# Attention probabilities turned in 32x32 blocks on VectorE and carried across partitions by transfers, in one fused layer on one core

## The chip, the cores and the metric

The kernel runs on one core of a Trainium2 chip. The time is the device time of one execution in microseconds (us), the median of three runs. The profile is that of one further execution.

## The reference

One layer with three stages, on 1024 tokens of 256 numbers, all in float32. A feed-forward stage with 8 experts and top-2 routing comes first, then an attention with 16 heads, then the same feed-forward again. The change lies in the attention:

```python
q, k = cat([q_c, rope(q_r)]), cat([k_c, rope(k_r)])      # 16 heads
scores = einsum('bhqd,bhkd->bhqk', q, k) / sqrt(192)
scores = where(causal, -inf, scores)                      # upper triangle masked
probs  = softmax(scores, axis=-1)
attn   = einsum('bhqk,bhkd->bhqd', probs, v)
out    = (attn + io) @ W_o                                # io: a small second attention
```

## The kernel before

Tokens lie in 8 tiles of 128. Weights are absorbed, so that a head's keys are one latent tile `keysT` for all heads, its queries `qT` come from a small product (`query`), and its values are 64 columns wide (`values`). The 16 heads are taken as 8 pairs; `body(g)` is one pair, on every engine. Pairs 1 to 6 run in a hardware loop, pair 0 and pair 7 are written out.

A pair has 16 units. Unit u is query tile qt = u // 2 of head u % 2, with scores of 128 queries against the w = 128 (qt + 1) keys up to the diagonal, which lie in one of two PSUM buffers `S` of two banks each. Each engine takes its instructions in the order written:

- TensorE computes the scores (`scores`, lines 1053 to 1057; L1053 to L1055 are a three-term product of rounded halves, L1057 a float32 product in two passes). In the units 0 to 3 it also adds the causal mask by a bf16 product (L1064). It turns the probabilities of the unit three places earlier, 128x128 at a time, into the PSUM banks `TB` (`probs_turn`, L1072), and multiplies turned probabilities by the values into bank `C` (`pv`, L1090): group 0 holds query tiles 0 to 3, group 1 tiles 4 to 7. It also computes the next queries into bank `M` (L1016 to L1020), and turns the reciprocal sums (`sums_turn`, L1080).
- VectorE adds the mask in the units 4 to 15 (L1434), takes the row maximum (L1436), copies most turned probabilities out of `TB` into `pT` (L1404), and scales `C` into `ctxT` (`context`, L1416).
- ScalarE takes the exponential (L714), copies the queries (`copy_swapped`, L665 to L670) and the remaining turned probabilities (`probsT_drain`, by L587).
- GpSimd rotates the queries (L498 to L501), subtracts rounded halves (L508, L536, L556) and spreads the reciprocal sums (L528).
- SyncE issues the transfers from and to memory; during the pairs it has nothing to do but the reload of the expert weights (L424).

TensorE may write scores of unit u only when the exponential of unit u - 2 is done (L1116). After pair 7, TensorE turns the last three units, projects tiles 0 to 3 (`project`, L1159), does the product of group 1 and projects tiles 4 to 7. The second feed-forward follows.

## Time and profile before

| what | us |
|---|---|
| median of three runs | 503.54 (503.5 to 504.07) |
| the profiled execution | 504.1 |
| its span, first to last instruction | 502.4 |
| first feed-forward and preparation | 0 to about 101 |
| eight pairs | about 101 to 408 |
| tail of the attention, second feed-forward | about 408 to 502 |

Busy time counts the time in which at least one instruction of an engine is in flight. TensorE's matmuls overlap, so the cost of one in a dense stretch is the distance from its start to the next start, and not its own duration.

### The profile page before, as it was taken

How to read it: one execution, taken by the hardware profiler on the slowest of the kernel's cores; microseconds unless marked ns; L12 is line 12 of the kernel's file. 1: busy time of each engine (PE TensorE's matmuls, PEld its weight loads, DVE VectorE, ACT ScalarE, POOL GpSimd, SP SyncE). 2: the span in 40 equal slices, each digit the busy share in tenths (PEclk: the TensorE clock that was granted, in tenths of full speed). 3: DMA queues.
4: the chain of work that ended last, by engine and by line, in shares of the span. 5: the costliest groups of instructions: out<-in, count | busy, mean ns of one | idle time of the engine just before them, and what ended most of it. 6: DMA issues, size and time to landing. Idle time of an engine off the chain costs nothing.

```text
span 502.4 us, 8039 instructions
## 1 busy us (share of the span) xinstructions
PE 483.3 (96%) x2668; PEld 352.2 (70%) x2668; DVE 338.4 (67%) x770; ACT 252.8 (50%) x535; POOL 213.1 (42%) x183
## 2 busy tenths in 40 slices
PE   7799999998999999999999999999999989999997
PEld 7588884675675675675675675775775668688885
DVE  4999983326876776776776776776776861439886
ACT  4411026555576676666666666666666462403000
POOL 3030053576428538538538538538538117101000
PEclk9899999979999999999999999999999999999999
DMA  8923030000000000000000000000400000000001
GB/s 286 386 74 84 1 106 1 1 0 2 0 1 1 2 0 0 0 0 0 0 0 0 0 0 0 0 0 0 167 1 0 2 1 0 1 0 0 23 21 43
DMA packets 6157, 15.12 MB, mean 30 GB/s; under 512 B 1392, under 2 KB 3960, under 8 KB 5752
## 3 DMA queue, kind: packets, MB, share of 16 engines
q1 hardware_dynamic: 6136, 14.84, 8.3%
q8 instruction: 13, 0.21, 0.2%
q14 instruction: 8, 0.07, 0.0%
HBM read 13.79 MB, written 1.05 MB: 30 GB/s over the span
## 4 chain that ended last, share of the span: by engine, by line
PE 86%; DVE 9%; issue 2%; ACT 2%; DMA 1%; ACTq 0%; DVEq 0%
PE C L1090 14%; PE TB L1072 12%; PE S L810 6%; PE S L812 6%; PE S L811 6%; PE S L1159 6%; PE S L1055 5%; PE S L1054 5%; PE S L1053 5%; PE S L1057 3%; DVE negmax L1436 3%; PE TB L1080 2%; PE S L908 1%; PE S L933 1%; DVE pT L1404 1%
## 5 line engine op out<-in xcount | busy, mean ns | idle before, releaser
L714 ACT ACTIVATE probs<-S,negmax 128x256 f32<-128x256 f32 (+7 forms) x128 | 95.2, 744 | 78.0 <-DVE negmax L1436 77.0
L1404 DVE COPY pT<-TB 128x512 f32<-128x512 f32 (+3 forms) x135 | 79.6, 590 | 51.8 <-PE TB L1072 50.6
L1072 PE MATMUL TB<-ident,probs 128*128 128x128 f32 x576 | 94.0, 279 | 7.5 <-ACT probs L714 4.7
L1436 DVE TENSOR_REDUCE negmax<-S 128x1 f32<-128x256 f32 (+7 forms) x128 | 96.8, 756 | 6.1 <-PE S L1064 2.7
L1072 PEld LDWEIGHTS TB<-ident,probs 128*128 128x128 f32 x576 | 64.5, 140 | 42.9 <-issue 21.3
L1090 PE MATMUL C<-pT,values 128*64 128x512 f32 (+3 forms) x384 | 71.9, 498 | 0.0
L1277 DVE SCALAR_TENSOR_TENSOR x<-S,wts,x 128x256 f32<-128x256 f32 x128 | 61.9, 484 | 8.0 <-PE S L812 4.0
L498 POOL TENSOR_TENSOR turned<-qT,cosT 64x512 f32<-64x512 f32 x32 | 41.0, 1280 | 58.9 <-ACT swapped L670 57.7
L810 PE MATMUL S<-whi,xhi 128*128 128x512 f32 x128 | 51.9, 405 | 0.0
L812 PE MATMUL S<-whi,xlo 128*128 128x512 f32 x128 | 50.8, 397 | 0.0
L811 PE MATMUL S<-wlo,xhi 128*128 128x512 f32 x128 | 50.8, 397 | 0.0
L1053 PE MATMUL S<-k_hi,q_hi 128*128 128x512 f32 (+3 forms) x128 | 50.1, 392 | 0.0
L1434 DVE TENSOR_TENSOR S<-S,causal 128x128 f32<-128x128 f32 x96 | 28.6, 297 | 29.7 <-PE S L1055 26.1
L1090 PEld LDWEIGHTS C<-pT,values 128*64 128x64 f32 x384 | 23.5, 136 | 34.9 <-issue 30.9
L1055 PE MATMUL S<-k_hi,q_lo 128*128 128x512 f32 (+3 forms) x128 | 45.9, 358 | 0.0
L1054 PE MATMUL S<-k_lo,q_hi 128*128 128x512 f32 (+3 forms) x128 | 45.8, 358 | 0.0
L499 POOL TENSOR_TENSOR swapped<-swapped,sinT 64x512 f32<-64x512 f32 x34 | 44.8, 1317 | 0.0
L501 POOL TENSOR_TENSOR qT<-turned,swapped 64x512 f32<-64x512 f32 x32 | 40.8, 1274 | 2.5
L587 ACT COPY pT<-TB 128x128 f32<-128x128 f32 (+3 forms) x57 | 23.1, 406 | 31.8 <-PE TB L1072 31.8
L459 POOL TENSOR_TENSOR xlo<-cpT_room,xhi 128x512 fp32r<-128x512 f32 x8 | 11.3, 1425 | 59.5 <-ACT xhi L603 59.5
L528 POOL TENSOR_TENSOR rwide<-rsum,ones 128x512 f32<-128x512 f32 x16 | 16.7, 1041 | 42.8 <-DVE rsum L1409 41.7
L1057 PE MATMUL S<-keysT,qT 128*128 128x128 f32 (+2 forms) x96 | 29.8, 393 | 0.7 <-DVE ctxT L1345 0.7
(178 smaller groups left out, 792.1 us busy)
## 6 DMA issues: line engine op xcount, KB each, us to landing
wq_room<-in_expert_w SPq DMA_DIRECT2D x8, 512.0 KB, 6.1
pT<-in_W_qc SPq DMA_DIRECT2D x1, 2048.0 KB, 12.3
pT<-in_W_o SPq DMA_DIRECT2D x1, 2048.0 KB, 18.0
x<-in_x SPq DMA_DIRECT2D x4, 256.0 KB, 3.4
wq_room<-in_W_qr SPq DMA_DIRECT2D x1, 1024.0 KB, 5.9
ctxT<-in_W_idx SPq DMA_DIRECT2D x1, 1024.0 KB, 4.9
out<-x SPq DMA_DIRECT2D x3, 256.0 KB, 2.4
pT<-in_W_kc SPq DMA_DIRECT2D x1, 512.0 KB, 13.2
```

Of the source, the lines that this page charges most:

```text
L714: act.activation(probs[:, u % 4, 0:P * (qt + 1)], S[u % 2][:, 0:P * (qt + 1)], ACT.Exp, bias=negmax[:, u % 4:u % 4 + 1], accum_out=sums[:, ...
L810: pe.matmul(bank, xhi[:, k, cols], whi[:, c, k, :], start=(k == 0), stop=False)
L811: pe.matmul(bank, xhi[:, k, cols], wlo[f][:, c, k, :], start=False, stop=False)
L812: mm = pe.matmul(bank, xlo[:, k, cols], whi[:, c, k, :], start=False, stop=(k == KD - 1))
L1053: pe.matmul(s[:, c:c + n], hi, k_hi[:, c:c + n], start=True, stop=False)
L1054: pe.matmul(s[:, c:c + n], hi, k_lo[:, c:c + n], start=False, stop=False)
L1055: mm = pe.matmul(s[:, c:c + n], lo, k_hi[:, c:c + n], start=False, stop=True)
L1072: mm = pe.transpose(bank[:, k * P:(k + 1) * P], probs[:, v % 4, kt * P:(kt + 1) * P], ident[:, :])
L1090: mm = pe.matmul(C[64 * h:64 * h + 64, q0:BANK], values[:, kt, :], pT[:, h, kt, q0:BANK], start=(kt == 0), stop=(kt == kts - 1))
L1277: ins = dve.scalar_tensor_tensor(out=x[:, t, :], in0=bank[:, e * O:(e + 1) * O], scalar=wts[:, t, 2 * c + e:2 * c + e + 1], in1=x[:, t, :] ...
L1404: dve.tensor_copy(dst, src_of(bank)).then_inc(free, 1)
L1436: dve.tensor_reduce(negmax[:, u % 4:u % 4 + 1], S[u % 2][:, 0:P * (qt + 1)], AX.X, ALU.max, negate=True).then_inc(negmax_ready, 1)
```

## The change

Per pair there are now 12 units. Query tiles 0 to 3 are units 0 to 3 with both heads at once, one head in each bank of `S`; then come (4, head 0), (4, head 1), (7, 0), (7, 1), (5, 0), (5, 1), (6, 0), (6, 1). There are three buffers `S`, the third in the place of the two banks `TB`. Scores of unit u wait for the exponentials of unit u - 3. Every unit gets its mask by the bf16 product on TensorE, and L1434 is gone.

The exponential writes into one of three SBUF tiles `stage`, the 128 columns of a key tile split into four pieces of 32 that lie 832 columns apart. Two units later VectorE turns the unit in place in blocks of 32x32 (`turn_blocks`): 12 instructions a pair, with the same 9216 columns in sum as the exponentials. After each batch of four units, 16 transfers from SBUF to SBUF, issued by SyncE, move the blocks (32 partitions by 832 columns each, 3328 bytes a partition) to the partitions where they belong, in one of two tiles `pT` (`spread_keys`). That is 48 transfers a pair and 384 in all. The transfers of a batch wait until the product that read their `pT` tile two batches earlier is done. The product with the values (`weigh`) reads runs of 32 columns from `pT`; it is done for the pair before, batch 0 at unit 1, batch 1 at unit 4, batch 2 at unit 8. It has 38 matmuls a pair where `pv` had 24, over the same columns.

All four queries of pair g + 1 are computed in pair g (units 3, 5, 7, 9). `sums_turn` writes into bank `M`, which the queries use as well, and sits at the units 2 and 10. GpSimd does the same operations as before in a new order. After pair 7, TensorE does batch 0, projects tiles 0 to 3, and does the batches 1 and 2 before tiles 4 to 7. The 128x128 turns of the probabilities and both sets of copies out of `TB` are gone.

```diff
+GROUPS = ((0, 1, 2, 3), (4, 7), (5, 6))
+UNIT = [(qt, (0, 1)) for qt in GROUPS[0]] + [(qt, (h,)) for pair in GROUPS[1:] for qt in pair for h in range(2)]
+NEXT_AT = {3: (0, 0), 5: (1, 0), 7: (0, 1), 9: (1, 1)}
+SUMS_AT = {1: 2, 0: 10}
+VALUES_AT = {1: 0, 4: 1, 8: 2}
...
+            def spread_keys(g, parity, j):
+                src, dst = stage[j], pT[(parity + j) % 2]
+                for b in range(4):
+                    for s in range(4):
+                        sp.dma_start(dst[32 * s:32 * s + 32, b * SLOT:(b + 1) * SLOT],
+                                     src[32 * b:32 * b + 32, s * SLOT:(s + 1) * SLOT]).then_inc(landed[j], 16)
+            def body(g, parity):
+                first = isinstance(g, int) and g == 0
+                for j in range(BATCHES):
+                    sp.wait_ge(staged, UNITS * g + 4 * (j + 1))
+                    if j == 0 and not first:
+                        sp.wait_ge(middle_done, g)
+                    if j == 1:
+                        sp.wait_ge(c_full, cr.n if first else c_group(g - 1, 1) + 1)
+                    if j == 2:
+                        sp.wait_ge(c_full, c_group(g, 0) + 1)
+                    spread_keys(g, parity, j)
...
+            def exponential(u, h):
+                act.activation(slots(stage[j])[:, :, h, at:at + w, :].rearrange("p a k n -> p k a n"),
+                               S[u % 3][:, from_col:from_col + w * P].rearrange("p (k a n) -> p k a n", a=4, n=32), ACT.Exp,
...
-            def probs_turn(use, v, c):
-                for k in range(n):
-                    mm = pe.transpose(bank[:, k * P:(k + 1) * P], probs[:, v % 4, kt * P:(kt + 1) * P], ident[:, :])
...
+                for i, h in enumerate(heads):
+                    at = i * BANK + P * qt
+                    mm = pe.matmul(S[u % 3][:, at:at + P], identb[:, :], causal[:, :], start=False, stop=True)
...
+            def weigh(g, parity, j):
+                pe.wait_ge(landed[j], 256 * (g + 1))
+                for kt in range(max(tiles) + 1):
+                    for h in range(2):
+                        mm = pe.matmul(cols[64 * h:64 * h + 64, t0:t0 + (count - 1) * out_step + 1:out_step, :],
+                                       values[:, kt, :], blocks.rearrange("p a t n -> p t a n"),
...
+            def turn_blocks(g, u):
+                dve.wait_ge(probs_ready, EXPS * g + exps_until(u))
+                blocks = slots(stage[j])[:, :, heads[0]:heads[-1] + 1, at:at + w, :].rearrange("p a h k n -> p a h (k n)")
+                dve.transpose(out=blocks, in_=blocks).then_inc(staged, 1)
```

## Rows read from the trace of the kernel before

**Rows 1.** The page: busy share of each engine; TensorE's granted clock in 40 slices.

```profile
PE 483.3 (96%) x2668; PEld 352.2 (70%) x2668; DVE 338.4 (67%) x770; ACT 252.8 (50%) x535; POOL 213.1 (42%) x183
...
PEclk9899999979999999999999999999999999999999
```

**Rows 2.** Busy time by stretch: window, PE, PEld, DVE, ACT, POOL busy, clock, DMA.

```profile
218.00:258.00 40.00, 39.36 (x236) 27.20 (x235) 27.97 (x52) 26.49 (x61) 21.88 (x18) 1.00 0.00 0
```

**Rows 3.** TensorE in order of time, pair 3 to 4: start, duration, line, tiles, count.

```profile
229.75 1.94 PE L1090 MATMUL C<-pT,values 128*64 128x512 f32 x8
...
240.04 0.66 PE L1072 MATMUL TB<-ident,probs 128*128 128x128 f32 x4
240.45 0.48 PE L1053 MATMUL S<-k_hi,q_hi 128*128 128x512 f32 x1
...
244.30 0.87 PE L1090 MATMUL C<-pT,values 128*64 128x256 f32 x8
245.10 0.66 PE L1072 MATMUL TB<-ident,probs 128*128 128x128 f32 x4
...
259.92 0.22 PE L1064 MATMUL S<-causal,identb 128*128 128x128 bf16 x1
259.99 0.55 PE L1072 MATMUL TB<-ident,probs 128*128 128x128 f32 x3
...
267.60 1.94 PE L1090 MATMUL C<-pT,values 128*64 128x512 f32 x8
```

**Rows 4.** Groups of instructions by line (the page): count, busy us, mean ns.

```profile
L1404 DVE COPY pT<-TB 128x512 f32<-128x512 f32 (+3 forms) x135 | 79.6, 590 | 51.8 <-PE TB L1072 50.6
L1072 PE MATMUL TB<-ident,probs 128*128 128x128 f32 x576 | 94.0, 279 | 7.5 <-ACT probs L714 4.7
...
L1434 DVE TENSOR_TENSOR S<-S,causal 128x128 f32<-128x128 f32 x96 | 28.6, 297 | 29.7 <-PE S L1055 26.1
...
L587 ACT COPY pT<-TB 128x128 f32<-128x128 f32 (+3 forms) x57 | 23.1, 406 | 31.8 <-PE TB L1072 31.8
```

**Rows 5.** Groups with shapes kept apart: costs of single instructions.

```profile
L1404 DVE COPY pT<-TB 128x512 f32<-128x512 f32 x87 | 59.5, 684 | 23.9 <-PE TB L1072 22.7
...
L499 POOL TENSOR_TENSOR swapped<-swapped,sinT 64x512 f32<-64x512 f32 x34 | 44.8, 1317 | 0.0
...
L670 ACT ACTIVATE swapped<-M 32x512 f32<-32x512 f32 x32 | 18.9, 591 | 0.4
...
L714 ACT ACTIVATE probs<-S,negmax 128x1024 f32<-128x1024 f32 x16 | 17.9, 1117 | 6.7 <-DVE negmax L1436 6.3
...
L1404 DVE COPY pT<-TB 128x128 f32<-128x128 f32 x16 | 4.5, 284 | 7.7 <-PE TB L1072 7.7
```

**Rows 6.** SyncE's transfer issues in order of time: start, duration, line, tiles, count.

```profile
33.60 3.49 SPq L408 DMA_DIRECT2D wcp<-in_W_cp  x1
...
68.59 0.43 SPq L418 DMA_DIRECT2D ctxT<-in_W_iout  x1
88.31 0.75 SPq L421 DMA_DIRECT2D ctxT<-ctxT  x1
```

**Rows 7.** Transfers: KB each, median us from issue to landing.

```profile
out<-x SPq DMA_DIRECT2D x3, 256.0 KB, 2.4
...
out<-x SPq DMA_DIRECT2D x2, 128.0 KB, 1.7
```

**Rows 8.** TensorE in order of time, first pair: first scores of the pairs 0 and 1.

```profile
101.35 0.46 PE L1057 MATMUL S<-keysT,qT 128*128 128x128 f32 x2 [0.69 <-DVE ctxT L1345]
...
146.10 0.39 PE L1057 MATMUL S<-keysT,qT 128*128 128x128 f32 x2
```

**Rows 9.** TensorE in order of time, behind the last scores of pair 7.

```profile
408.21 0.49 PE L1072 MATMUL TB<-ident,probs 128*128 128x128 f32 x3
...
412.21 7.07 PE L1159 MATMUL S<-absV,ctxT 128*128 128x256 f32 x32
...
419.12 1.04 PE L1072 MATMUL TB<-ident,probs 128*128 128x128 f32 x8
...
433.17 1.09 PE L766 MATMUL TB<-ident,probs 128*128 128x128 f32 x8
```

More of the change, by code:

```diff
@@ L89, with m_count @@
 M_ORDER = [("gate", 0, 0), ("gate", 0, 1)] + [("query", h) for h in range(2)]
+M_OWN = 2
+M_TURN = [("sums", 1)] + [("query", h, half) for half in range(2) for h in range(2)] + [("sums", 0)]
+def m_count(g, key):
+    first = len(M_ORDER) + M_OWN
+    if isinstance(g, int) and g == 0:
+        return first + M_TURN[1:].index(key)
+    start = first + len(M_TURN) - 1 + (g - 1) * len(M_TURN)
+    if isinstance(g, int) and g == PAIRS - 1:
+        return start + [("sums", 1), ("sums", 0), ("last", 1)].index(key)
+    return start + M_TURN.index(key)
@@ L135, in turn_tail @@
-def turn_tail():
-    last = turn_items(PAIRS - 1)
-    seen = [0, 0]
-    for items in last.values():
-        for _, _, b, prior in items:
-            seen[b] = prior + 1
-    order = [("probsT", v, c) for v in range(UNITS - LAG, UNITS) for c in range(chunks_of(v))] \
-        + [("sumsT", 1)] + ffn_turns(1, 2)
-    out = {}
-    for i, key in enumerate(order):
-        out[key] = (i % 2, seen[i % 2])
-        seen[i % 2] += 1
-    return out
+T_TAIL = ffn_turns(1, 2)
 def build(nc, a, out):
@@ L318, in build @@
         rsum_ready, rwide_ready = sem("rsum_ready"), sem("rwide_ready")
+        staged, landed, middle_done = sem("staged"), [sem(f"landed{j}") for j in range(BATCHES)], sem("middle_done")
         out_done = sem("out_done")
@@ L730, in body @@
                         act.activation(sp_, ssc, ACT.Exp, bias=snm, accum_out=ssum).then_inc(sexp_ready, 1)
[L731 to L734 removed]
+                    if u == SUMS_AT[1] and not first:
+                        drain((M, m_full, m_free, m_count(g, ("sums", 1))), rT[:, 1, :], lambda bank: bank[:, :])
+                    if u == SUMS_AT[0]:
+                        drain((M, m_full, m_free, m_count(g, ("sums", 0))), rT[:, 0, :], lambda bank: bank[:, :])
             body(0)
@@ L1075, in sums_turn @@
[L1075 to L1093 removed]
+                        mm = pe.matmul(s[:, c:c + n], lo, k_hi[:, c:c + n], start=False, stop=(c + n < w))
@@ L1132, in body @@
-                    for kt in PV_AT[0].get(u, ()):
-                        pv(0, kt, c_group(g, 0))
-                    for item in probs_items[1:]:
-                        turn(g, *item)
-                    if queries_at(u, g):
-                        i, h, half = queries_at(u, g)
-                        if i == 2:
+                    if u in (MERGED, MERGED + 1):
+                        pe.wait_ge(qlo_ready, 2 * g + u - MERGED + 1)
+                    scores(u)
+                    if u in VALUES_AT and not first:
+                        weigh(g - 1, 1 - parity, VALUES_AT[u])
@@ L1139, in body @@
+                    if first and u in OWN_AT:
+                        query(OWN_AT[u], 1, len(M_ORDER) + OWN_AT[u])
+                    if u in NEXT_AT and not last:
+                        h, half = NEXT_AT[u]
+                        if (h, half) == (0, 0):
                             pe.wait_ge(wslo_ready, g + 2)
-                        query(rotation(g, i), h, half)
+                        query(h, half, m_count(g, ("query", h, half)))
                     if first:
@@ L1144, in body @@
                                 index_steps[name]()
-                    for item in items[u]:
-                        if item[0] != "probsT":
-                            turn(g, *item)
-            body(0)
-            with pe.Fori(1, PAIRS - 1) as g:
-                body(g)
-            body(PAIRS - 1)
+                    if u == SUMS_AT[1] and not first:
+                        sums_turn(2 * g - 1, m_count(g, ("sums", 1)))
+                    if u == SUMS_AT[0]:
+                        sums_turn(2 * g, m_count(g, ("sums", 0)))
+            body(0, 0)
+            with pe.Fori(1, PAIRS - 1, 2) as g:
+                body(g, 1)
+                body(g + 1, 0)
+            body(PAIRS - 1, 1)
             def project(t):
```

432 lines of the change are left out of this document (184 added, 248 removed).

## The prediction

> **What bounds the kernel now.** I read the page first, then the busy time by stretch, then TensorE in order of time through one pair. The page has TensorE busy for 96% of the span at its upper level of 2.4 GHz nearly throughout [rows 1]. In a stretch of 40 us inside the pairs it is busy for 39.4 us, against 28.0 on VectorE, 26.5 on ScalarE and 21.9 on GpSimd, and no transfer runs [rows 2]. So the time of a pair is the length of TensorE's own list. The same product (L1090, tiles 0 and 1) begins at 229.75 and again at 267.60: a pair takes 37.85 us [rows 3]. For the stages around it: the first pair's scores begin at 101.35 and the second's at 146.10, 44.75 us [rows 8]; six pairs of 37.85 us follow; pair 7 ends its scores at 408.21, some 35.0 us after it began; from there to the first turn of the next stage at 433.17 the tail takes 25.0 us [rows 9]. Together 331.8 us. All before 101 and after 433 is left alone by the change, but for places in SBUF and PSUM.
>
> **TensorE's list after the change, per pair.** In a dense stretch the cost is from start to start. Four turns take from 240.04 to 240.45, 0.103 us each [rows 3]; over the whole pair I take 0.106. There are 576 in all [rows 4], 72 a pair: 7.6 us go. (Their busy time of 94.0 us would say 11.7 a pair, but it counts the overlap with what follows.) The stalls behind these turns go too, some 0.7 us a pair (ScalarE and the full `TB`, [rows 4], 7.5 us in all over the turns). Twelve masks more come in; one stands 0.07 us before the next start [rows 3]: 0.8 us. The product with the values keeps its columns but is cut into 38 matmuls for 24. The first narrow ones of before, widths 256 and 128, two heads, two passes each, take 0.80 us for eight [rows 3], where the columns alone at the wide ones' rate (1.87 us for eight of 512 columns, 0.234 each) would be 0.70. So a narrow one costs some 0.02 more, and the 28 additional passes 0.3 to 0.6 us. The list is then 37.85 - 7.6 - 0.7 + 0.8 + 0.4 = 30.8 us.
>
> **Reading runs of 32 columns.** No row shows a moving operand in such pieces. From below the bound is nothing (128 bytes in a row is much for one read); a gain is excluded, since the columns are the same. From above I take every pass at twice its cost, 9 us a pair. I take nothing, since products of 512 and of 128 columns both run near one rate.
>
> **VectorE.** Its 28.0 of 40 us [rows 2] are 26.5 a pair. The copies out of `TB` (79.6 us / 8 = 10.0) and the masks (28.6 / 8 = 3.6) go [rows 4], and four maxima are merged with their neighbours, 0.6 us: 12.3 are left. A block turn isn't in the trace. The nearest row is the copy: 684 ns for 512 columns and 284 for 128, so 0.15 us and 1.04 ns a column [rows 5]. Twelve instructions with 9216 columns: 1.8 + 9.6 = 11.4 us. From below the same, since no VectorE row here is faster a column. From above each 128 columns as an instruction by itself, 72 x 0.284 = 20.4 us. I take 11.4, as the copy is one element a cycle and a turn moves the same elements. VectorE has then 23.7 us a pair, below the 30.8.
>
> The row of 284 ns is also where the Trainium skill comes in: "VectorE: DVE Perf Modes", section The three transpose paths, gives 311 ns for 128x128 in bf16. It agrees in size with the copy of 128 columns, but doesn't say what a longer one costs; if all were paid in such pieces (72 x 0.311, an estimate from that page, 22.4 us), VectorE would need 34.7 us and set the pair. That is the second rival below.
>
> **ScalarE and GpSimd.** ScalarE loses its copies out of `TB`, 23.1 / 8 = 2.9 of 25.1 us a pair [rows 2, 4]: 22.2. The exponential writes the same elements in runs of 32; 1117 ns for 1024 columns [rows 5] stands. GpSimd keeps its 20.7 us. Both are below TensorE.
>
> **Transfers.** SyncE now issues 48 a pair and waits only for VectorE and TensorE. What one costs in a row of 16 the trace doesn't show. A plain one is issued in 0.43 us; the only one from SBUF to SBUF, of small pieces, took 0.75; one behind a full queue took 3.49 [rows 6]. By bytes, 128 KB more take 0.7 us more to land [rows 7], so the 104 KB here 0.57. I take 0.5, nearest to the plain row and to the bytes: 8 us a batch and 2 us to land [rows 7], 24 us a pair on SyncE, hidden under 31. The room is bounded: batch 1 can start only after unit 7 is turned (at unit 9) and is wanted at unit 4 of the next pair, some 13.5 us of TensorE's list later; the other two have 15 us and more. So it is hidden up to 0.67 us a transfer by the 48 a pair in 32 us, and by the one batch up to 0.7.
>
> A rule that speaks against the change: the Trainium skill, "SBUF — State Buffer", section Door 1: The DMA port swizzle, says that 32 partitions reach 8 of 16 ports, measured at 189 GB/s. That makes 0.56 us a transfer (an estimate from that page), 27 us a pair: near the edge, still hidden. No transfer between SBUF quadrants is in this trace, so it is not borne out.
>
> **New waits.** TensorE waits for unit u - 3 where it waited for u - 2, and no longer for `TB`. Laying the three lists beside each other unit by unit, one wait stays: `sums_turn` at unit 10 needs bank `M`, which ScalarE frees with its third copy (3 x 0.59 us, [rows 5]) of the query of unit 9, behind the exponential. Behind it stand the scores of unit 11. I count 1.2 us for it and 0.2 for others, which gives 32.2 us a pair. Should this wait be covered, the pair is 30.8 to 31.
>
> **The stages.** First pair: 64 turns and the product of group 0 go (6.8 + 2.5 us), but TensorE waits at unit 3 for the low half of the next query weights, which GpSimd now does last: two rotations of three operations, two subtractions and this one, each about 1.3 us [rows 5], some 12 us after the second query, until about 120; then 21 us of list. 41 us. Pair 7 has no queries (4.9 us off 30.8), but VectorE keeps its 24: 27 us. Tail: batch 0 (2.5), four tiles projected (from 412.21 to 419.12 two of them, 13.8 [rows 9]), the sums (0.6), the batches 1 and 2 (6.8): 23.7. The transfers of batch 2 (two turns, 8 and 2 us) land during the projections. Sum: 41 + 6 x 32.2 + 27 + 23.7 = 284.9 for 331.8, so 46.9 us less. The profiled execution took 504.1, 0.6 above the median: 457.2, and 457 as median.
>
> **Rivals.** One us a pair is worth 7 us.
> - Dearer block turns: VectorE 12.3 + 20.4 = 32.7, with 2.5 of waits 35.2 a pair, 478. For it: the operation is unmeasured. Against: a copy of the same elements isn't paid so.
> - Transfers at 0.75 us, the row from SBUF to SBUF: 36 us of SyncE a pair, 37 with the waits, 490. For it: that row. Against: its pieces were of a few bytes.
> - The slower side: one mechanism, the serial chain of 48 transfers. From 0.81 us each (38.8 us a pair) everything is eaten up; at 1.0, with only half of the partitions' paths at work in a transfer and reads and writes meeting on them, it is 49 a pair, some 575. VectorE, ScalarE and TensorE then all wait for `landed`.
> - The values product at double cost for its short runs: 41 a pair and 9 in the tail, about 525.
> - Other waits between the three engines, the pair at 34: 470.
> - The transposes don't leave the path (TensorE waits just as long for VectorE): 503, hardly possible with 24 against 38 us.
>
> **Chances.** Forecast 0.55 (445 to 468), dearer turns 0.12, transfers at 0.75 0.12, chain of transfers above 0.81 0.09, values product 0.04, other waits 0.06, none 0.02. Faster by over 0.2% (what a measurement of this kernel can tell from no change) 0.85, within 0.02, slower 0.13. The range has to take in 478 and 490: 445 to 490 holds about 8 in 10.
>
> **What would show it.** The turns (L1072) gone and a pair in 31 to 33 us between equal products; TensorE still busy above 90% and at 2.4 GHz; block turns at about 1.2 us for 1024 columns; SyncE's issues near 0.5 us and its queue idle between batches; the wait of TensorE in front of `weigh` near zero; a short wait in front of `sums_turn` on ScalarE. It is wrong if 16 transfers take more than 11 us, if a block turn of 1024 columns takes 2 us, or if the narrow products cost more than 0.13 us a pass.

## The result, and the profile after

| | before | after |
|---|---|---|
| median, us | 503.57 | 481.06 (479.83 to 483.74, four runs) |
| ratio | 1 | 0.9558, interval 0.9516 to 0.96 |
| profiled execution, its span | 504.1, 502.4 | 479.83, 478.1 |

The change saves 22.5 us; 46.5 were forecast. The medians below leave out the few executions that fell in a slower state at a lower granted clock (two of the six of reload_pair6, one of the four of combined). The page of the changed kernel, busy shares and TensorE's clock in 40 slices of some 12 us:

```profile
PE 430.6 (90%) x2412; PEld 323.3 (68%) x2412; DVE 315.4 (66%) x603; ACT 228.6 (48%) x478; POOL 213.4 (45%) x183
...
PEclk9899999976799999999999999999999879999999
```

TensorE has fallen from 96% to 90% [rows 1], and its clock has two dents, in the slices 9 to 11 (before, slice 9 alone, [rows 1]) and in the slices 32 and 33, which is new. Where they lie in time shows the busy time by stretch (window, PE, PEld, DVE, ACT, POOL busy, granted clock, DMA share, GB/s). The windows are cut at the places from which the prediction counts its stages: the first scores of pair 0, pair 1, a pair of the loop, the first scores and the end of pair 7, the first turn of the second feed-forward.

```profile
105.84:156.75 50.91, 41.10 (x181) 30.52 (x181) 22.20 (x33) 26.33 (x57) 28.35 (x24) 0.80 0.20 47
232.28:264.36 32.08, 29.67 (x187) 21.50 (x186) 23.08 (x28) 22.33 (x52) 21.93 (x18) 1.00 0.67 158
349.11:375.60 26.49, 24.59 (x168) 17.59 (x167) 20.86 (x26) 13.18 (x33) 6.67 (x6) 1.00 0.76 203
375.60:408.69 33.09, 25.48 (x146) 18.67 (x146) 12.99 (x29) 8.51 (x12) 10.40 (x5) 0.85 0.61 147
408.69:478.10 69.41, 66.12 (x320) 55.04 (x320) 46.44 (x144) 10.25 (x16) 5.05 (x4) 1.00 0.05 16
```

Against the stages of before:

| stage | before | forecast | after |
|---|---|---|---|
| up to the first scores | 101.35 | as before | 105.84 |
| first pair | 44.75 | 41 | 50.91 |
| six pairs, each | 37.85 | 32.2 | 32.06 |
| pair 7 | 35.0 | 27 | 26.5 |
| tail | 25.0 | 23.7 | 33.1 |
| second feed-forward | 69.2 | as before | 69.4 |

The loop and pair 7 came out as forecast. The three edges together, start, first pair and tail, take 4.5 + 9.9 + 9.4 = 23.8 us more than forecast; the other stages take 1.1 us less, which makes the 22.6 us by which the profiled execution missed its 457.2. Three waits of TensorE stand in the start and the first pair, in order of time (start, duration, line, tiles, and in brackets the idle time before it and what ended it):

```profile
105.84 1.19 PE L1048 MATMUL S<-keysT,qT 128*128 128x128 f32 x4 [5.21 <-POOL qT L487]
...
128.83 0.80 PE L1015 MATMUL M<-cp_hi,ws_hi 128*128 128x512 f32 x1 [6.29 <-POOL ws_lo L494]
...
153.53 1.12 PE L1068 MATMUL M<-ident,rwide 128*128 128x128 f32 x4 [3.51 <-ACT swapped L661]
```

The first is unknown to the kernel before: its first scores waited 0.69 us [rows 8]. In the loop the same view has these:

```profile
229.88 0.50 PE L1015 MATMUL M<-cp_hi,ws_hi 128*128 128x512 f32 x1 [0.19 <-ACT rT L578]
251.13 0.66 PE L1068 MATMUL M<-ident,rwide 128*128 128x128 f32 x4 [1.26 <-ACT swapped L661]
259.59 0.66 PE L1068 MATMUL M<-ident,rwide 128*128 128x128 f32 x4 [0.95 <-POOL rwide L514]
```

The query product of 512 columns has 0.80 us in the first pair and 0.50 here, the turn of the sums (four of 128 columns) 1.12 and 0.66: the first pair runs in part at the lower level, 1.2 GHz. The busy time by stretch shows where (granted clock in the last column but two):

```profile
105.84:109.11 3.27, 3.27 (x11) 2.77 (x12) 0.42 (x1) 2.39 (x6) 0.72 (x1) 0.54 0.00 0
112.90:118.70 5.80, 5.80 (x18) 4.33 (x18) 0.92 (x2) 2.25 (x7) 2.11 (x2) 0.50 0.00 0
128.83:133.00 4.17, 4.17 (x12) 3.36 (x12) 0.00 (x0) 1.61 (x3) 0.00 (x0) 0.53 0.02 4
153.53:156.75 3.22, 3.22 (x12) 2.63 (x12) 0.23 (x1) 1.65 (x3) 3.06 (x3) 0.51 0.70 167
```

Three of the four stand behind the three waits. The second stands behind no wait, but behind 32 passes of 8 columns each (L970). In the tail:

```profile
368.39 3.03 PE L1086 MATMUL C<-room,values 128*64 128x256 f32 x28 [1.17 <-DMA room<-room]
...
383.26 1.12 PE L1086 MATMUL C<-room,values 128*64 128x512 f32 x2 [7.44 <-DMA room<-room]
```

The long wait is that for pair 7's batch 0. Before batch 2 there is none.

SyncE's issues, in order of time around the end of pair 6, and the line of all 384 with its time to landing:

```profile
354.64 12.06 SPq L390 DMA_DIRECT2D room<-room  x19
366.75 2.02 SPq L409 DMA_DIRECT2D wq_room<-in_expert_w  x4
368.88 31.41 SPq L390 DMA_DIRECT2D room<-room  x48
```

```profile
L390 SPq DMA_DIRECT2D room<-room x384: 507/595/1926, 137.5 to 399.7; - x192
...
DMA to landing us min/median/max: 2.1/2.2/7.2
```

SyncE gives one transfer every 0.64 us, 16 in 10.1 us, 48 in 30.2 to 30.7 us of a pair of 32.06. From 354.64 to 400.3 it never rests, and between pair 6 and pair 7 it also has the reload of the expert weights (L409), which is 2 MB. VectorE's last turn of pair 7's batch 0, and the landing of that batch's last transfer, in the chain of waits:

```profile
363.80 1.24 DVE L1399 STREAM_TRANSPOSE room<-room 128x1024 f32<-128x1024 f32 x1
```

```profile
379.28 3.94 DMA room<-room
```

So batch 0 was turned at 365.04 and was issued from 368.88 on: SyncE had pair 6's batch 2 until 366.75 and the reload until 368.77. The 16 issues end at 379.2, and the last one lands 3.9 us later, where 2.2 is usual.

### The profile page after: what moved, and what is told of

The parts are those of the page before. It is cut to its first block, busy times and chain, and to the rows that moved or that the text cites. A ratio compares the mean times of both kernels' runs of the same rounds, so it can differ in the third digit from the quotient of the medians.

```text
span 478.1 us, 7463 instructions
## 1 busy us (share of the span) xinstructions
PE 430.6 (90%) x2412; PEld 323.3 (68%) x2412; DVE 315.4 (66%) x603; ACT 228.6 (48%) x478; POOL 213.4 (45%) x183
## 4 chain that ended last, share of the span: by engine, by line
PE 67%; DVE 12%; SPq 7%; ACT 6%; issue 3%; POOL 2%; DMA 1%; ACTq 0%; DVEq 0%; POOLq 0%
PE C L1086 11%; SPq L390 6%; PE S L1145 6%; PE S L809 5%; PE S L811 5%; PE S L810 5%; PE S L1048 5%; PE S L1055 4%; PE S L1056 4%; PE S L1057 4%; DVE x L1256 3%; PE M L1015 2%; PE S L907 1%; PE S L932 1%; ACT room L699 1%
## 5 line engine op out<-in xcount | busy, mean ns | idle before, releaser
L699 ACT ACTIVATE room<-S,negmax 128x256 f32<-128x256 f32 (+7 forms) x128 | 94.4, 740 | 90.0 <-DVE negmax L1409 63.4
L1409 DVE TENSOR_REDUCE negmax<-S 128x1 f32<-128x640 f32 (+3 forms) x64 | 65.0, 1015 | 58.2 <-PE S L1060 58.1
L1399 DVE STREAM_TRANSPOSE room<-room 128x768 f32<-128x768 f32 (+4 forms) x96 | 92.5, 965 | 0.0
L1086 PE MATMUL C<-room,values 128*64 128x256 f32 (+3 forms) x608 | 69.4, 380 | 8.6 <-DMA room<-room 8.6
L484 POOL TENSOR_TENSOR turned<-qT,cos_room 64x512 f32<-64x512 f32 x32 | 41.0, 1282 | 65.5 <-ACT swapped L661 65.4
L1086 PEld LDWEIGHTS C<-room,values 128*64 128x64 f32 x608 | 41.0, 139 | 33.5 <-issue 9.3
L1413 DVE TENSOR_REDUCE negmax<-S 128x2 f32<-128x256 f32 (+3 forms) x32 | 25.9, 808 | 20.0 <-PE S L1060 20.0
L514 POOL TENSOR_TENSOR rwide<-rsum,ones 128x512 f32<-128x512 f32 x16 | 16.7, 1041 | 33.4 <-DVE rsum L1383 31.9
L1055 PEld LDWEIGHTS S<-k_hi,q_hi 128*128 128x128 f32 x128 | 24.7, 193 | 7.4 <-issue 3.2
L809 PEld LDWEIGHTS S<-whi,xhi 128*128 128x128 f32 x128 | 24.4, 191 | 6.6 <-DVE x L1256 1.2
L1145 PE MATMUL S<-absV,ctxT 128*128 128x256 f32 x128 | 28.7, 384 | 0.0
## 6 DMA issues: line engine op xcount, KB each, us to landing
room<-in_W_o SPq DMA_DIRECT2D x1, 2048.0 KB, 18.7
```

Source lines behind the costliest of these rows:

```text
L699: act.activation(slots(stage[j])[:, :, h, at:at + w, :].rearrange("p a k n -> p k a n"), S[u % 3][:, from_col:from_col + w * P].rearrange( ...
L809: pe.matmul(bank, xhi[:, k, cols], whi[:, c, k, :], start=(k == 0), stop=False)
L1055: pe.matmul(s[:, c:c + n], hi, k_hi[:, c:c + n], start=True, stop=False)
L1086: mm = pe.matmul(cols[64 * h:64 * h + 64, t0:t0 + (count - 1) * out_step + 1:out_step, :], values[:, kt, :], blocks.rearrange("p a t n -> ...
L1145: mm = pe.matmul(bank[:, 0:O], ctxT[:, g, t * P:(t + 1) * P], absV[:, g, :], start=(g == 0), stop=(g == PAIRS - 1))
L1399: dve.transpose(out=blocks, in_=blocks).then_inc(staged, 1)
```

## The experiments

### The first pair and the start

**own_first.** The merged unit 0 needs both heads' rotated queries. In the changed kernel, the second half of head 0's query is computed behind that wait; here it is computed ahead of it, in the wait.

```diff
+                    if first and u == 0:
+                        query(0, 1, len(M_ORDER))
+                        index_steps["selected"]()
                     if u == 0:
                         pe.wait_ge(roped, rotation(g, 1, 0) + 1)
...
-                    if first and u in OWN_AT:
-                        query(OWN_AT[u], 1, len(M_ORDER) + OWN_AT[u])
+                    if first and u == 1:
+                        query(1, 1, len(M_ORDER) + 1)
...
```

> The changed kernel, with only the order of the first pair altered: TensorE does the own query of head 0 and the product of the selected rows before the scores of unit 0, for which it otherwise waits 5.2 us on the rotation of both heads; ScalarE and GpSimd do their part of that query in the same place. Theory A (the lost time lies ahead of the pairs and in the first one, where merged units and GpSimd's serial work are waited for): the wait of 5.2 us before unit 0 goes, GpSimd starts its chain about 4 us earlier, the wait of 6.3 us at unit 3 shrinks to 1 to 3 us; 8 to 10 us off, 471 to 473 us. The pairs 1 to 6 stay at 32.1 us. Rival B (the first pair is set by the small second attention on VectorE, or the waits are given back behind): 0 to 3 us off.

Measured: 473.49 us, ratio 0.9415 (0.938 to 0.9451), 7.6 us less than the changed kernel. The first pair takes 43.34 us:

```profile
105.94:149.28 43.34, 33.54 (x146) 23.75 (x145) 22.97 (x33) 24.13 (x54) 27.57 (x24) 0.86 0.22 52
```

The first scores still begin at 105.94, but the wait of 5.21 us is filled with work that stood behind it. The wait for `ws_lo` stays at 6.29 us and only comes earlier, at 121.26 for 128.83. So the wait at unit 0 is a cause, worth 7.6 us with what it did to the clock (0.86 for 0.80); the wait at unit 3 is another, which did not shrink to 1 to 3 us as theory A had it.

**wslo_earlier.** Only the order on ScalarE and GpSimd in the first pair.

```diff
-WEIGHTS_AT = {0: 2, 1: 0}
+WEIGHTS_AT = {0: 1, 1: 0}
...
-                elif not last:
+                if not last:
                     low_query_weights(g + 1)
...
-                if first:
-                    low_query_weights(1)
```

> One order alone is changed in the first pair: ScalarE and GpSimd make the two halves of pair 1's query weights ahead of the correction terms of the second query half, where they made them behind. Theory A (the wait of 6.29 us before the query product of unit 3 is GpSimd's list order, and the low TensorE clock of the first pair follows from its waits): the wait shrinks to under 3 us, the first pair takes 44 to 48 us for 50.91, its granted clock rises above 0.80, the time is 475 to 478 us against 481. Rival B (GpSimd's whole list up to there is late, whatever its order): a wait of about the same length stands at the second query half's correction or at unit 3 still, the first pair stays within 1 us of 50.9, the time at 480 to 481.

Measured: 479.06 us, ratio 0.951 (0.9494 to 0.9526): 2.0 less by the medians, with an interval that overlaps that of the changed kernel. The wait is 2.66 us for 6.29, as theory A has it, but the first pair takes 49.43 us, more than A's 44 to 48, the time lies above A's 475 to 478, and the clock didn't rise:

```profile
106.75:156.18 49.43, 43.26 (x181) 33.06 (x181) 23.02 (x33) 26.52 (x57) 28.25 (x24) 0.78 0.20 48
```

3.6 us of idle time went, and TensorE is busy for 43.26 us where it was for 41.10, with the same 181 matmuls. The 32 passes of 8 columns, which stand ahead of the wait that the edit shortens, take 2.9 us more, which is more than all of it. Here, and in the changed kernel:

```profile
110.19 6.83 PE L968 MATMUL C<-ctxT 128*128 128x8 f32 x32
```

```profile
109.11 3.94 PE L970 MATMUL C<-ctxT 128*128 128x8 f32 x32
```

These 2.9 us can't be laid to the edit: half_bytes, which leaves TensorE's list as it is, has 6.83 us there too, and combined and combined_reload, whose first pairs are the same, have 5.64 and 3.63. So one profile can't say what the shorter wait is worth; the executions give 2.0 us by their medians.

### The loop

**sums_later.** The turn of the sums goes behind the scores of unit 11, one unit later, when ScalarE has freed bank `M`.

```diff
-SUMS_AT = {1: 2, 0: 10}
+SUMS_AT = {1: 2, 0: 11}
```

> The changed kernel with the turn of the reciprocal sums of group 0 at unit 11 and not at unit 10. It waits 1.26 us a pair (3.5 in the first) for ScalarE's copy of the query of unit 9. Theory A (that wait is TensorE's, and SyncE's list of 48 x 0.64 = 30.7 us is the next bound): the pair falls from 32.06 us to 30.9 to 31.3, 5 to 8 us off. Rival B (the units behind it wait for the exponentials in its place): the pair stays above 31.7 us, under 2 us off.

Measured: 475.34 us, ratio 0.9428 (0.9408 to 0.9449), 5.7 less. The wait of 1.26 us is gone from the loop, a pair takes 31.0 to 31.2 us:

```profile
217.57:248.53 30.96, 29.43 (x187) 21.56 (x187) 22.87 (x29) 22.07 (x51) 21.80 (x19) 1.00 0.71 168
```

The gain of a pair is 1.0 us and not 1.26: the wait for GpSimd's spread of the sums at unit 2 has grown from 0.95 to 1.5 to 1.6 us.

**before_masks_pe.** The kernel before with all masks on TensorE, 12 a pair more (by one constant, and an accumulation left open for them).

```diff
-MASK_ON_DVE = 4
+MASK_ON_DVE = 2 * 8
```

> The kernel before, with one part of the change alone: the mask of every unit is added by the bf16 product on TensorE, and VectorE adds none. By the forecast's sum TensorE's list, which bounds a pair, grows by 12 masks of 0.07 us, 0.8 us a pair, less what VectorE's shorter way from scores to maximum (0.33 us less in a unit) takes off the stalls: plus 3 to 6 us, 507 to 509 us. Rival: the stalls of TensorE go with the shorter way and the kernel gets faster, 500 to 503 us.

Measured: 506.64 us for 504.14, ratio 1.0048 (1.0031 to 1.0065); a pair takes 38.34 us for 37.86. The masks alone cost TensorE 0.48 us a pair net, 2.5 us in all where 3 to 6 were expected, and relieving VectorE (311.7 us busy for 338.4) brought nothing, since VectorE doesn't bound this kernel [rows 2].

**half_bytes.** Each transfer moves half the columns; head 1's turned probabilities are left out.

```diff
-                        sp.dma_start(dst[32 * s:32 * s + 32, b * SLOT:(b + 1) * SLOT],
-                                     src[32 * b:32 * b + 32, s * SLOT:(s + 1) * SLOT]).then_inc(landed[j], 16)
+                        sp.dma_start(dst[32 * s:32 * s + 32, b * SLOT:b * SLOT + SLOT // 2],
+                                     src[32 * b:32 * b + 32, s * SLOT:s * SLOT + SLOT // 2]).then_inc(landed[j], 16)
...
```

> The changed kernel with transfers of half the columns (52 KB for 104 KB each), as many as before: head 1's turned probabilities are left out. One transfer in a row of 16 takes 0.64 us from start to start in the changed kernel. Theory A (SyncE's issue is what it costs): it stays at 0.60 to 0.65 us, the share of the DMA engines falls to a half, the pair stays at 32.1 us. Rival B (the bytes are what it costs, as the forecast's 0.57 us for 104 KB had it): 0.35 to 0.45 us a transfer, and the wait in the tail goes.

Measured: 481.46 us in one run, the time of the changed kernel. SyncE's line and the loop's window:

```profile
L390 SPq DMA_DIRECT2D room<-room x384: 507/591/2014, 139.9 to 402.2; - x192
```

```profile
232.28:264.36 32.08, 29.66 (x186) 21.51 (x186) 23.07 (x28) 22.34 (x51) 21.93 (x19) 1.00 0.31 79
```

With half the bytes the DMA engines are busy 0.31 of the time for 0.67, and an issue takes 591 ns for 595. The price of a transfer in the loop is SyncE's issue, not its bytes. In the tail the bytes count a little: the wait before batch 0 is 5.71 us there, for 7.44.

**extra_transfers.** Six transfers of 4 KB more a pair, whose landing is waited for with the rest.

```diff
+                for b in range(2):
+                    sp.dma_start(spare[32 * b:32 * b + 32, j, :], src[32 * b:32 * b + 32, 0:32]).then_inc(landed[j], 16)
...
```

> The changed kernel with two more small transfers behind each batch (32 partitions by 128 bytes, to an unused place), 54 a pair for 48. Theory A (SyncE's issue is 0.64 us a transfer, and its list lies within 2 us of TensorE's): 54 x 0.64 = 34.6 us, so the pair rises from 32.06 to 34.5 to 35 us, TensorE waits for landed in every pair, and 16 to 20 us come on: 497 to 502 us. Rival B (the transfers have room): the pair stays at 32 us.

Measured: 500.1 us in one run; a pair takes 34.4 to 34.7 us. SyncE in the loop:

```profile
234.37 1.24 SPq L394 DMA_DIRECT2D spare<-room  x2
235.71 10.10 SPq L391 DMA_DIRECT2D room<-room  x16
```

A transfer of 4 KB is issued in 0.62 us, one of 104 KB in 0.63. 54 of them are 34.4 us, and that is now the pair: SyncE never rests, and TensorE waits 0.6 to 1.8 us before its products with the values. So the edge that the prediction set at 0.67 us for 48 transfers is real, and the changed kernel stands just inside it.

### The tail

**reload_later.** The reload of the expert weights goes behind pair 7's batch 0.

```diff
+                    if j == 0 and isinstance(g, int) and g == PAIRS - 1:
+                        sp.wait_ge(wslo_ready, PAIRS)
+                        for c in range(CHUNKS):
+                            sp.dma_start(wraw[:, c, :, :], a["expert_w"][:, c, :, :]).then_inc(wexp_again[c], 16)
...
```

> The changed kernel, with the reload of the expert weights (4 transfers of 512 KB) issued by SyncE behind batch 0 of the last pair and not ahead of it. Theory A (in the tail TensorE waits 7.4 us for batch 0 because SyncE's list is late and the reload stands ahead of it): batch 0 lands 3 to 5 us earlier, the wait falls to 3 to 4 us, 2 to 4 us off in all. Rival B (the end of the attention is set by batch 2, which lands as late as before, since SyncE's list has the same length): the wait falls but under 1 us is gained.

Measured: 480.98 us, ratio 0.9548 (0.9532 to 0.9564). The waits:

```profile
379.95 4.54 PE L1087 MATMUL C<-room,values 128*64 128x512 f32 x16 [3.90 <-DMA room<-room]
403.44 3.03 PE L1087 MATMUL C<-room,values 128*64 128x256 f32 x28 [1.00 <-DMA room<-room]
408.82 0.63 PE L766 MATMUL S<-ident,room 128*128 128x128 f32 x4 [1.76 <-DVE room L1207]
```

The wait before batch 0 is halved, and two others appear: for batch 2, and for the normalised tiles of the next stage. Theory A holds for the wait, rival B for the time. With the reload behind it, batch 0 lands at its usual time after the last issue; the chain of waits has

```profile
377.68 2.23 DMA room<-room
```

So 3.5 of the 7.44 us are the reload's: the last issue ends 1.6 us earlier without it, and lands in 1.7 us less. The 3.9 us that are left are SyncE's own list of transfers.

**act_issues_last.** In pair 7, ScalarE issues half of each batch's transfers.

```diff
+                    if last and u in (6, 10):
+                        spread_half((u - 6) // 4)
...
             body(PAIRS - 1)
+            spread_half(2)
...
```

> The changed kernel; of the 48 transfers of the last pair ScalarE's queue issues half (8 of each batch), SyncE the other half. ScalarE has room there, as it copies no queries in that pair. Theory A (the tail is long because SyncE issues one transfer in 0.64 us, whatever its bytes, and has 16 or more still to issue when the scores are done): batch 2 lands about 389 and not 402 us, the wait before the last pair's batch 0 falls from 7.4 us to under 2, and 7 to 9 us go: 472 to 474 us. Rival B (the transfers themselves, on their way between partitions, are what is late): the wait stays above 4 us and under 3 us go.

Measured: 479.93 us, ratio 0.9529 (0.9481 to 0.9577): no gain, against both of the figures expected of theory A. ScalarE in order of time shows why:

```profile
367.07 3.88 ACTq L717 DMA_DIRECT2D room<-room  x6
371.00 1.11 ACT L700 ACTIVATE room<-S,negmax 128x1024 f32<-128x1024 f32 x1 [4.03 <-issue]
```

An issue costs ScalarE about 0.65 us too, and the exponentials behind it wait 4 us; so everything behind them comes later. The wait before batch 0 is still 6.28 us. That is what rival B has, a wait above 4 us and under 3 us gained, but with ScalarE's delay in it the run doesn't show B's reason.

**pool_issues_last.** GpSimd, idle there, issues pair 7's batch 0.

```diff
+                for b in range(4):
+                    for s in range(4):
+                        pool.dma_start(pT[1][32 * s:32 * s + 32, b * SLOT:(b + 1) * SLOT],
+                                       stage[0][32 * b:32 * b + 32, s * SLOT:(s + 1) * SLOT]).then_inc(landed_last, 16)
...
```

> The 16 transfers of the last pair's batch 0 are issued by GpSimd, which is idle there, and no more by SyncE; the rest stays. Theory A (SyncE's list sets the tail): batch 0 lands 5 us or more earlier and batches 1 and 2 end their issues near 390 for 400; the wait before batch 0 falls below 3 us; the tail takes 26 to 29 us for 33.1 and the time is 474 to 477. Rival B (GpSimd needs more than 1.2 us for each issue, or the DMA engines are full of the reload's 2 MB in that stretch): the wait before batch 0 stays above 5 us and the time at 479 or more.

Measured: 480.54 us, ratio 0.952 (0.9496 to 0.9544). GpSimd's row, the landing in the chain of waits, and the time to landing of GpSimd's 16 transfers:

```profile
365.56 7.99 POOL L535 DMA_DIRECT2D room<-room  x16 [6.63 <-DVE room L1414]
```

```profile
373.06 11.71 DMA room<-room
```

```profile
DMA to landing us min/median/max: 2.5/8.4/11.7
```

GpSimd issues one in 0.5 us and is done at 373.56, but the last lands 11.7 us after its issue, where 2.2 is usual. The product waits 8.13 us. This is rival B's second half. With the issues out of the way, the landing delays batch 0. It isn't GpSimd's queue as such, since one of its transfers landed within 2.5 us. The busy time by stretch of the same kernel (DMA share in the last column but one) shows what does:

```profile
370.00:375.00 5.00, 4.49 (x34) 3.30 (x31) 2.76 (x4) 1.58 (x4) 4.60 (x9) 1.00 1.01 292
375.00:380.00 5.00, 1.69 (x11) 1.26 (x9) 5.00 (x7) 3.05 (x6) 0.00 (x0) 0.96 1.04 258
380.00:385.00 5.00, 0.19 (x2) 0.19 (x4) 1.35 (x2) 1.50 (x2) 0.00 (x0) 0.50 1.02 252
```

The DMA engines are full for 15 us, with the reload (issued from 366.54 on) and the batches together.

**tail_half.** In pair 7 alone, 8 of 16 transfers a batch.

```diff
+                kept = 2 if isinstance(g, int) and g == PAIRS - 1 else 4
...
-                    for s in range(4):
+                    for s in range(kept):
...
```

> In the last pair alone each batch issues 8 of its 16 transfers; the other half of the turned probabilities is left out there (their places keep an earlier pair's data), so two groups of columns of the last pair's context are wrong. Theory A (the tail waits for SyncE's list of 48 issues at 0.64 us behind the reload, and TensorE's clock falls in the wait): the wait of 7.44 us before batch 0 falls to 2 us or less, the granted clock of the tail rises from 0.84 above 0.93, the tail takes 26 to 28 us for 33.1, the time is 474 to 476. Rival B (the tail waits for VectorE, ScalarE and the expert weights' reload, the transfers only end last): the tail stays above 31 us, the time at 479 or more.

Measured: 476.68 us, ratio 0.9458 (0.9442 to 0.9474), 4.4 less; the tail takes 30.3 us at a clock of 0.89. The wait before batch 0 is still 5.86 us, and the chain of waits has this piece in front of it:

```profile
373.24 0.60 SPq L391
373.88 7.91 DMA room<-room
```

Its last transfer was issued at 373.2, 5.4 us earlier than in the changed kernel (378.65), and then landed late. Neither theory fits: SyncE's list and the landing beside the reload both count.

**reload_pair6.** The reload stands in pair 6, two of its four transfers behind each of the batches 0 and 1.

```diff
+                    if isinstance(g, int) and g == PAIRS - 2 and j < 2:
+                        sp.wait_ge(wslo_ready, PAIRS)
+                        for c in range(2 * j, 2 * j + 2):
+                            sp.dma_start(wraw[:, c, :, :], a["expert_w"][:, c, :, :]).then_inc(wexp_again[c], 16)
...
```

> The changed kernel with one thing moved: SyncE's reload of the expert weights (four transfers, 2 MB) stands in pair 6, two behind its batch 0 and two behind its batch 1, and no more ahead of pair 7's batch 0. Theory A (batch 0 of pair 7 lands late because the DMA engines are full of the reload, and batch 2 because SyncE's list is long: the two costs add up in the tail): the wait of 7.44 us before batch 0 falls below 3 us, no new wait of more than 1.5 us stands in pair 6 or before batch 2, the granted clock of the tail rises above 0.93, and the time falls by 4 to 8 us, to 473 to 477. Rival B (the reload costs the same wherever it stands, since the DMA engines are busy for 0.67 of their time already): waits of 3 us or more appear in pair 6 or 7 and the time stays at 479 or more.

Measured: 475.92 us, ratio 0.9441 (0.9428 to 0.9455), 5.1 less. TensorE's waits, and the windows of pair 7 and of the tail, whose border is here 378.03, where the last scores end:

```profile
369.36 4.49 PE L1087 MATMUL C<-room,values 128*64 128x256 f32 x28 [2.57 <-DMA room<-room]
380.65 2.38 PE L1087 MATMUL C<-room,values 128*64 128x512 f32 x16 [2.40 <-DMA room<-room]
402.20 3.03 PE L1087 MATMUL C<-room,values 128*64 128x256 f32 x28 [1.76 <-DMA room<-room]
```

```profile
348.67:378.03 29.36, 26.06 (x168) 18.22 (x167) 20.86 (x26) 13.16 (x33) 6.71 (x6) 0.94 0.81 207
378.03:405.16 27.13, 22.97 (x146) 17.60 (x146) 11.97 (x30) 8.51 (x12) 8.66 (x5) 1.00 0.59 139
```

The tail takes 27.1 us for 33.1: the wait before batch 0 is 2.40 us for 7.44, and the clock of the tail is 1.00 for 0.85. But pair 7 takes 29.4 us for 26.5: the wait for pair 6's batch 2 is 2.57 us for 1.17, and its 28 passes, behind that wait, take 4.49 us for 3.03, at the lower clock. With 1.76 us before batch 2, these waits are what SyncE's list is still worth. Theory A holds for the tail's wait and clock and for the time; its bound of 1.5 us for new waits doesn't.

**project_first.** The projections of the pairs 0 to 6 go ahead of pair 7's batch 0.

```diff
+            project(0, range(PAIRS - 1))
+            project(1, range(PAIRS - 1))
+            weigh(PAIRS - 1, 1, 0)
+            project(2, range(PAIRS - 1))
+            project(3, range(PAIRS - 1))
             sums_turn(2 * PAIRS - 1, m_count(PAIRS - 1, ("last", 1)))
+            for t in range(GT):
+                project(t, range(PAIRS - 1, PAIRS))
...
```

> The changed kernel; behind the last scores TensorE first does seven of the eight products of the tiles 0 and 1 of the projection, which need nothing of the last pair, then batch 0 of the values product and the rest. Theory A (SyncE's list sets the tail): the wait of 7.4 us is filled with work, but TensorE then waits for batch 2, which lands at 402 us as before; 2 to 4 us go, 477 to 479 us. Rival B (TensorE's own list sets the tail): 7 us go, 474 us.

Measured: 479.68 us, ratio 0.9512 (0.9472 to 0.9553): within its interval no gain. The wait of 7.44 us before batch 0 goes, but projections wait 3.66 us for ScalarE's last exponential instead, batch 2 waits 1.19 us for its transfers, and the next stage 1.59 us for VectorE. The 28 passes behind the wait of 3.66 us take 9.18 us, where the next 28 take 6.31: the lower clock has only moved. The last transfer is issued at 400 to 402 in either order.

### Together

**combined** is own_first, sums_later, wslo_earlier and project_first in one.

> Four edits together: head 0's second query half ahead of unit 0's wait (alone 7.6 us), the turn of the sums one unit later (alone 5.7 us), pair 1's query weights ahead of the correction terms, and the projections of pairs 0 to 6 ahead of the last pair's batch 0 (alone 1.4 us at most). If the gains add, as waits of different stretches should: 465 to 468 us. If the first pair's two edits meet at the same GpSimd list and the tail is set by the transfers of batch 2: 468 to 471.

Measured: 462.0 us (457.95 to 462.1), ratio 0.9141 (0.9099 to 0.9184): 19.1 us less than the changed kernel, where the four alone gave, by the medians, 7.6 + 5.7 + 2.0 + 1.4 = 16.7. The gains add; that they more than add isn't shown, as the executions of one kernel lie 4 to 6 us apart in several of these runs.

**combined_reload** has the reload in pair 6 as well; **combined_noproj** is that without project_first.

> The four edits of the combined kernel (462.05 us) with the reload in pair 6 as well. Theory A: the wait before batch 2 in the tail (SyncE 2 us earlier) shortens or goes, 456 to 460 us. Rival B (the pair of 31.0 us is as long as SyncE's 48 issues of 0.64 us, so that 2 MB more in pair 6 displace them): pair 6 grows by 2 us or more and the time is 461 or more.

> As the previous kernel, but the projections stay behind the last pair's batch 0, as in the changed kernel. Theory A (with batch 0 landed in time their order is worth nothing): within 1.5 us of the previous kernel. Rival B (batch 0 still lands late, and the projections of pairs 0 to 6 are what hides it): 3 us or more slower than the previous kernel.

Measured: 466.09 us, ratio 0.9242 (0.9212 to 0.9272), and 465.73 us, ratio 0.9241 (0.9212 to 0.9269). The first is slower than **combined**, by 4 us, as its rival B has it, but not for B's reason: pair 6 keeps its 31.1 us. Waits for the batches 1 and 2 of pair 6 stand in pair 7, 1.32 and 2.88 us, and behind the second the 28 passes take 4.71 us for 3.03; the first projections, behind a wait of 3.62 us, take 8.82 us for 6.31; the wait before the last batch 2 is 1.51 us. What of this makes the 4 us, traces can't say: the profiled execution of combined took 465.75 us, beside 465.48 for combined_reload, and there is no trace of a shorter one. So what the reload in pair 6 costs beside the other edits, when alone it gains 5.1, stays open. It fits that at 31.0 us a pair the 48 issues of 0.64 us leave no room for four more, but that was not shown. The two agree with each other, so the order of the projections is worth nothing once the reload is elsewhere (theory A of the second). **combined** remains the fastest kernel here.

## Why the prediction was right or wrong

**TensorE's list and the waits of a pair: 32.2 forecast, 32.06 measured**, but two errors cancel. TensorE is busy for 29.67 us in a pair where the list was put at 30.8, and waits 1.26 + 0.95 + 0.19 = 2.4 us where 1.4 was counted. The wait of `sums_turn` for bank `M` was named, with its place and 1.2 us; it is 1.26. The wait for GpSimd's spread of the sums at unit 2 was missed. The list was 1.1 us too long. Adding up TensorE's rows from start to start, over 229.75 to 267.60 before and 232.28 to 264.36 after, gives the terms. The turns were 7.5 us for the 7.6 taken. The products with the values went from 8.65 to 8.23 us, where 0.4 more were counted: the 28 additional passes cost nothing, and that is 0.8 of the 1.1 us. The masks added 1.4 us for 0.8 (net of what they save elsewhere 0.48, by before_masks_pe), and the scores, queries and sums together take 1.2 us less, which wasn't counted. The stalls that went were 0.5 us for 0.7. "31 when the wait is covered" is what sums_later shows, 31.0 to 31.2.

**Block turns: right.** 1.2 us for 1024 columns was forecast, from the copy's 0.15 us and 1.04 ns a column [rows 5]. The first line below, of the page, has 96 of them at a mean of 965 ns, 92.5 us, 11.6 a pair for 11.4; the second has those of 1024 columns alone, at 1234 ns. VectorE is busy for 23.08 us a pair for 23.7 forecast. The rival of dearer turns falls, and with it the estimate from the Trainium skill's 311 ns for 128x128 ("VectorE: DVE Perf Modes", section The three transpose paths), taken once per 128 columns.

```profile
L1399 DVE STREAM_TRANSPOSE room<-room 128x768 f32<-128x768 f32 (+4 forms) x96 | 92.5, 965 | 0.0
...
L1399 DVE STREAM_TRANSPOSE room<-room 128x1024 f32<-128x1024 f32 x24 | 29.6, 1234 | 0.0
...
L1086 PE MATMUL C<-room,values 128*64 128x256 f32 (+3 forms) x608 | 69.4, 380 | 8.6 <-DMA room<-room 8.6
```

**Reading runs of 32 columns: right.** The last line above has all products with the values, 608 in 69.4 us busy. Busy time counts overlaps, so the price is taken from start to start:

```profile
350.84 2.37 PE L1086 MATMUL C<-room,values 128*64 128x512 f32 x16
353.15 1.56 PE L1048 MATMUL S<-keysT,qT 128*128 128x384 f32 x4
```

Batch 0's 16 passes, with 5120 columns in sum, take 2.31 us, 0.45 ns a column. Before, eight passes of 512 contiguous columns took 1.87 us [rows 3], 0.46 ns a column. The rival of double cost is excluded.

**Transfers: the size was off, the conclusion for the loop held.** 0.5 us was taken for one issue, 0.64 is what SyncE needs, and landing takes the 2 us that were taken. The bound of 0.67 by 48 a pair was right to within what extra_transfers shows, so in the loop they are hidden, with 1.4 us to spare. The wrong step is the choice within the range: the price was taken from the bytes and from a plain issue, and half_bytes shows that it isn't bytes. The Trainium skill's 189 GB/s for 32 partitions ("SBUF — State Buffer", section Door 1: The DMA port swizzle), which made 0.56 us, is not what limits here: at 104 KB in 0.64 us SyncE feeds 166 GB/s, and at half the bytes the distance stays. Of the rows from which 0.5 us was taken, that of 0.75 us was the one from SBUF to SBUF; that the 3.49 us of [rows 6] belonged to a full queue no row shows.

**The tail: a wrong step, 9.4 us.** Its sum of 23.7 us lets batch 0 begin right behind the last scores. It has no term for the wait for batch 0, which is 7.44 us, and none for the clock: TensorE is busy for 25.5 us in the tail, and for 23.0 in that of reload_pair6, where the clock is 1.00 for 0.85. So 7.4 us of the miss are the wait and 2.5 the clock; the list itself is 0.7 us shorter than forecast. The prediction looked at batch 2 instead, and there it was right: its transfers do land during the projections. Batch 0 comes late for three reasons. SyncE's price, 0.64 us for 0.5, makes 10.4 us of the 16 issues for 8, and it lets SyncE run close behind TensorE, so that it enters pair 7 with a backlog of 1.7 us. The reload of 2 MB, which SyncE issues ahead of pair 7 in both kernels, now stands in that queue and meets 48 transfers on the same DMA engines; reload_later prices it at 3.5 us of the wait. Pair 7 itself is only 26.5 us long, less than SyncE's 30.7. reload_pair6 gives 6.0 us back in the tail and loses 2.9 of them in pair 7. That neither GpSimd nor ScalarE as an issuer helped fits: the first left the landing late, the second held up the exponentials. The reload behind batch 0 did shorten that wait; it gained nothing because others appeared.

**The first pair: a wrong step, 9.9 us.** The wait at unit 3 was foreseen, with its reason and with the length of GpSimd's chain: some 12 us after the second query, and it is 11.4 (117.4 to 128.8). But that puts that query at 108, where it ended at 117.4, and the end at "about 120" lies 18.7 us after the first scores; it came 23.0 after them. Behind it, "21 us of list" and the pair's waits make the rest of the 41 us (the two terms alone make 39.7); it took 27.9. What was left out is the lower clock. By the granted clock of the stretches above, an estimate, it costs 3.8 us ahead of the end of the second query and 3.5 us behind the wait, 7.3 in all. Another 2.3 us are the wait of 3.51 us for bank `M`, where the loop's 1.2 was taken. Part of the dent was there before the change: at 106.90 to 112.94, behind the same 32 passes of 8 columns, the kernel before ran at a granted clock of 0.52, which [rows 1] shows as one slice at 7.

**"All before 101 is left alone": a wrong step, 4.5 us.** The merged units make the first scores wait for the rotation of both heads on GpSimd. The change didn't touch the preparation, but it changed what the first unit needs. own_first gives back 7.6 us of this term and the last by filling the wait.

**Rivals.** The chain of transfers above 0.81 us didn't come about (0.64); 490 at 0.75 us and 478 for dearer turns lie on either side of the 481, but neither mechanism is the cause: the loop is as forecast. What came was a case that the list of rivals didn't have, the edges of the pipeline. Of the 23.8 us, by the sums above, some 10 are the lower clock, 10 are waits inside the first pair and the tail, and 4.5 the later start.

## What to carry to other kernels

A pipelined change is forecast in the loop and lost at its edges: for the first round ask what the first, now larger, unit must wait for and what could fill that wait, and for the last round which other work the queue that the change loads has there. A queue that is busy for 95% of a round is hidden only in the rounds where nothing else is on it. TensorE's list at an edge is to be priced at the clock that it will have there, which is not that of the loop. A transfer that is issued often is to be priced by its issue. By half_bytes and extra_transfers together, fewer and larger ones should gain at the same bytes; no run here tries it.

## What the runs showed of the hardware

- An issue on SyncE of a transfer from SBUF to SBUF between quadrants of partitions takes 0.59 us, and 0.62 to 0.64 from start to start, for 4 KB, 52 KB and 104 KB alike; on ScalarE about 0.65, on GpSimd 0.50 (16 in 7.99 us).
- Where the DMA engines also carry the reload (share about 1.0), the last transfer of a batch lands 3.9, 7.9 or 11.7 us after its issue (changed kernel, tail_half, pool_issues_last), and 2.2 us at a share of 0.67.
- TensorE's clock fell to the lower level after idle stretches in the first pair and the tail (0.50 in 380 to 385 of pool_issues_last, behind the wait) and stayed there into the work that followed: the 16 passes of batch 0 took 4.54 us, and 2.38 in reload_pair6, where the wait was shorter.
- It also fell without any idle time: behind 32 passes of 8 columns each, through which TensorE was busy, it was 0.52 in the kernel before (106.90 to 112.94), 0.50 in the changed kernel (112.90 to 118.70) and 0.55 in own_first (105.94 to 109.40). These 32 passes themselves took 3.6 to 6.8 us in kernels with the same list there.
